# Moving two gate/up product groups behind the last projection, and re-assigning one accumulator bank of the experts' outputs

### What is the reference?

```python
x = x + xattn0(layernorm(x), ctx, pos)          # 32 heads of 8, rotary
# ffn0, on n = layernorm(x):
h   = n @ down_w + down_b
out = sum_e gate[e] * (gelu(gelu(h_masked_e) @ w1[e] + b1[e]) @ w2[e] + b2[e])   # top 2 of 8, 20 tiles of 128
out = out + 0.1 * shared(h)
x   = x + (out @ up_w + up_b) + (gelu(n) @ core_w + core_b)                        # core product
x = x + xattn1(layernorm(x), ctx, mask) @ Wo    # 16 heads of 128, 8 key heads
# ffn1, on n = layernorm(x) cast to fp8:
ff_gate, ff1 = n @ w_gating[0], n @ w_gating[1]   # 256 -> 1024 each
x = x + fp8(gelu(ff_gate) * ff1) @ w_linear       # 1024 -> 256
```

### What does the change do?

Four edits. Batch 1's core product is issued ahead of all its hidden pairs. The outputs of the experts rotate over banks 5, 3, 1, 4 in place of 5, 3, 1, 0, and the turned idle share takes bank 0 in place of bank 4. The gate and up products of batch 0's second block leave step 18 and stand behind the last projection, at the head of the gated stage. The filler there goes from ten products to six.

```diff
-        "w2": [5, 3, 1, 0], "idle_t": [4], "acc_t": [2],
+        "w2": [5, 3, 1, 4], "idle_t": [0], "acc_t": [2],
...
-    PAIRS, CORE = -(-len(ORDER) // 2), 3
+    PAIRS = -(-len(ORDER) // 2)
...
     def multiply(self, pe, vis):
         t, ps, sem = self.t, self.t.ps, self.t.sem
+        self.core(pe, 1)
         for p in range(self.PAIRS):
             self.hidden(pe, 1, p)
-            if p == self.CORE:
-                self.core(pe, 1)
...
-    EARLY_GATES = (16, 16, 18, 18)
+    EARLY_GATES = (16, 16)
...
-    NORM_FILL = 10
+    NORM_FILL = 6
...
     def multiply(self, pe):
         t = self.t
+        for i in range(2, 2 * self.BLOCKS):
+            self.spread(pe, 0, *divmod(i, 2))
         warm(pe, t, self.NORM_FILL)
         self.turn_x(pe, 1)
```

### Where does the old version spend its time?

How to read it: one execution, slowest core, us unless ns; L and a number is a source line. 1 busy time by engine, 2 the same in 40 slices (tenths; PEclk the granted TensorE clock), 3 DMA queues, 4 the chain that set the end, 5 groups by cost and what they waited for, 6 DMA issues and landing times.

```text
span 143.6 us, 3004 instructions; the slowest of 8 cores (142.3 to 143.6 us)
## 1 busy us (share of the span) xinstructions
PE 130.5 (91%) x1018; PEld 112.6 (78%) x1018; DVE 103.8 (72%) x270; ACT 93.2 (65%) x260; POOL 52.8 (37%) x110
## 2 busy tenths in 40 slices
PE   0698799999989989999998999999999999999791
PEld 0686446777889579898997889999999999989670
DVE  6719695976945957968867378997797799814981
ACT  4673975676899968789231458866666566756351
POOL 5680669899437824490001121312211303300100
PEclk9999999999999999999999999999999999999999
DMA  4649999999999700000000000000000000000002
GB/s 112 148 111 299 257 297 316 312 320 285 320 315 329 306 0 0 0 5 0 0 0 0 7 0 2 0 0 5 0 0 0 5 0 0 0 9 0 0 0 73
DMA packets 2847, 13.75 MB, mean 96 GB/s; under 512 B 784, under 2 KB 1552, under 8 KB 2192
## 3 DMA queue, kind: packets, MB, share of 16 engines
q1 hardware_dynamic: 2416, 13.55, 30.8%
q10 hardware_dynamic: 416, 0.02, 0.2%
HBM read 13.30 MB, written 0.26 MB: 94 GB/s over the span
## 4 chain that ended last, share of the span: by engine, by line
PE 69%; DVE 11%; ACT 8%; issue 4%; POOL 4%; DMA 3%; SPq 0%; POOLq 0%; DVEq 0%; ACTq 0%
PE bank L1453 10%; PE bank L1491 10%; PE bank L1464 5%; PE bank L1482 5%; PE bank L1121 5%; PE bank L1104 4%; PE bank L596 4%; ACT hidden L1196 3%; PE bank L1038 3%; DMA ctx<-in_ctx 3%; PE bank L1473 2%; PE bank L1382 2%; PE bank L1395 2%; PE bank L574 2%; PE bank L1749 2%
## 5 line engine op out<-in xcount | busy, mean ns | idle before, releaser
L1566 POOL TENSOR_TENSOR vision_probs<-vision_probs,vision_den 128x256 f32<-128x256 f32 x16 | 9.8, 610 | 29.2 <-DVE vision_den L1593 29.2
L1453 PEld LDWEIGHTS bank<-xt,vis 128*128 128x128 f32 x128 | 16.6, 191 | 1.8 <-ACT queries L1514 0.8
L1453 PE MATMUL bank<-xt,vis 128*128 128x128 f32 x128 | 17.0, 276 | 0.0
L1491 PE MATMUL bank<-vis,vision_mixed_t 128*128 128x256 f32 x64 | 16.3, 379 | 0.0
L378 POOL TENSOR_TENSOR ln_rstd<-ln_var,minus_half 128x1 f32<-128x1 f32 x6 | 3.4, 572 | 29.0 <-DVE ln_var L364 29.0
L1527 ACT ACTIVATE vision_probs<-vision_scores,vision_top 128x129 f32<-128x129 f32 x32 | 12.5, 394 | 2.4 <-DVE vision_top L1588 2.4
L953 DVE TENSOR_REDUCE top<-bank 128x4 f32<-128x512 f32 x16 | 10.9, 688 | 3.6 <-PE bank L574 3.4
L1491 PEld LDWEIGHTS bank<-vis,vision_mixed_t 128*128 128x128 f32 x64 | 12.2, 190 | 1.6
L690 ACT ACTIVATE probs_hi<-bank 128x512 f16<-128x512 f32 x16 | 9.6, 599 | 5.0 <-PE bank L596 5.0
L1520 ACT ACTIVATE vision_mixed_t<-bank 128x256 f32<-128x256 f32 x16 | 6.1, 382 | 10.2 <-PE bank L1482 10.2
L1196 ACT ACTIVATE hidden<-bank,bias 128x128 f32<-128x128 f32 x42 | 11.5, 392 | 1.6 <-PE bank L1104 1.5
(11 more groups left out here) (206 smaller groups left out, 331.9 us busy)
## 6 DMA issues: line engine op xcount, KB each, us to landing
vis<-in_vis SPq DMA_DIRECT2D x1, 4096.0 KB, 30.6
gated_raw<-in_gated SPq DMA_DIRECT2D x1, 3072.0 KB, 14.8
moe<-in_moe SPq DMA_DIRECT2D x2, 1344.0 KB, 12.6
vis<-in_vis SPq DMA_DIRECT2D x1, 1024.0 KB, 11.8
front<-in_front SPq DMA_DIRECT2D x3, 256.0 KB, 5.4
moe<-in_moe SPq DMA_DIRECT2D x1, 520.0 KB, 13.6
rows<-in_rows SPq DMA_DIRECT2D x1, 388.0 KB, 17.7
x<-in_x SPq DMA_DIRECT2D x1, 256.0 KB, 2.8
```

The lines of the kernel that those rows point to most:

```text
L1453: last = pe.matmul(o[:, r * P:(r + 1) * P], self.weight("wq", k * H1 + g * REP + r, P), self.xt[b][:, k * P:(k + 1) * P], start=k == 0, st ...
L1491: last = pe.matmul(o[:, 0:D], self.zt[s % self.NT][:, r * P:(r + 1) * P], self.weight("wo", g * REP + r, D), start=g == 0 and r == 0, stop ...
L1566: pool.tensor_tensor(p, p, self.den[:, s, :].unsqueeze(2).to_broadcast([P, REP, P]), ALU.mult).then_inc(sem("attention_ready"), 1)
```

### How fast was the old version?

| | |
|---|---|
| median of 3 runs | 145.51 us (145.31 to 145.62) |
| profiled execution | 145.37 us |
| its span, slowest core | 143.6 us (8 cores: 142.3 to 143.6) |
| PE busy | 130.5 us, 91% |
| ACT busy / DVE busy / POOL busy | 93.2 / 103.8 / 52.8 us |
| chain that ended last, by engine | PE 69%, DVE 11%, ACT 8%, issue 4%, POOL 4%, DMA 3% |
| granted TensorE clock, slowest core | 1.0 of full speed |

### What did the forecast say?

PE was taken to bound the kernel at both places. 0.9 us at the attention's end plus 0.3 us in the experts' stage, 1.2 us off 145.51, gave 144.3 us, range 143.9 to 144.9.

### Faster or slower?

Faster: a run takes 0.51% less time than it did.

The changed kernel takes 144.39 us (median of 8 runs, 144.25 to 144.74). The kernel before took 145.18 us in the same comparison (8 runs, 144.89 to 145.63). The ratio is 0.9949, with a 95% interval of 0.9935 to 0.9962: faster by 0.5%, or 0.74 us (the two medians differ by 0.79 us).

What follows compares the result with a forecast made beforehand.

Steps and rivals of the forecast that it cites:

- the move at the end of the attention: Attention's last steps: sixteen gate and up matmuls of step 18 go behind the last projection, ending the kernel 0.9 us sooner.
- the experts' stage: Experts' outputs: the new banks gain 0.3 us and the core product's move nothing, so 0.3 us in all.
- The hole: PE's time during the norm behind the last projection: 0.89 us of products plus six fillers, 2.3 us, still fit.
- The strongest way to the other side: ACT's later gate and up passes, or the core product's ACT hole, cost over 1.2 us: 145.9 us; slower 0.03.
- the other half of that fear: Experts' stage: the core product's ACT hole, without its return, comes onto the outputs' chain; part of the slower case, 0.03.
- together nothing: Core product ahead of the pairs: ACT's first batch 1 tile delayed 0.4 us, its 0.39 us middle wait removed.
- the 0.3 us for the banks: Fourth output takes bank 4, so PE's 0.40 us wait for ACT's last hidden tile goes; 0.3 us counted.
- the banks' term: Experts' outputs: the gain of 0.3 us counted from PE's 0.40 us wait on bank 0.
- a little behind: Experts' stage to the attention: PE nearly gapless, DVE keeps a little behind, so 0.3 us of the 0.4 counts.

### Why was the prediction right in its direction and too large in size?

The prediction gave 0.9 us to the move at the end of the attention and 0.3 us to the experts' stage, 1.2 us together; 0.74 us came. **That its 144.3 us lies so near the measured 144.39 us is in part luck.** It took the 1.2 us off 145.51, the median of three runs of the kernel before, and eight runs of that kernel gave 145.18. From there the same sum would have ended at 143.98 us: a starting point 0.33 us too high hid most of what was forecast in excess.

**The main cause is the move at the end of the attention.** The prediction took the sixteen gate and up matmuls (0.89 us) off the chain of PE that ends at the last residual, and put them where DVE and POOL compute the norm. This held. From the first query product to the last residual the kernel took 52.13 us before and 51.18 us after, and the rest to the last addition took 9.70 us both times. With the gated stage's edits alone the kernel took 144.40 us against 145.21 (ratio 0.9945); with them undone and the other edits kept it took 145.36 us, no faster than the kernel before (ratio 1.0004). The term was 0.9 us, and measured 0.95: the attention's last product of probabilities and values, which stood right behind the moved products, also went from 0.49 to 0.43 us, for a reason that is not shown.

**The hole held them, and not much more.** The prediction put 0.89 us of products and six fillers into it. PE then still waited 0.40 us for the norm; whether still fewer fillers would do was not tried. With ten fillers PE came late, and the stretch behind the last residual grew from 9.70 to 10.00 us.

**The strongest way to the other side did not come about at the end.** The fear was that ACT's three later passes over the moved products would come onto the chain of the norm. They ended at 132.22 us in the changed kernel's trace, and ACT then waited 1.04 us for batch 1's transposed input, where it had waited 2.42 us: it lost 1.38 us of idle time, for 1.3 forecast. It was the other half of that fear, the pause that the core product makes for ACT, that cost something.

**The step that failed is "together nothing" for the core product, and with it the 0.3 us for the banks.** The 0.3 us were to come from PE's wait of 0.40 us for ACT's last hidden tile, which ends when the fourth output takes bank 4 and not bank 0. For batch 1's core product (1.03 us of PE), now ahead of all hidden tiles, the prediction added up ACT's two pauses, a new one of about 0.4 us ahead of batch 1's tiles and an old one of 0.39 us in their middle, and found that ACT ends at the same time. For ACT's hidden tiles that is true (10.78 us behind the turn of batch 1, PE's transpose of that batch's input, before and 10.70 after). But between the two places stands ACT's tanh of batch 0, a small instruction on which DVE's gates wait. Before, the pause came behind the tanh, afterwards it came ahead of it. The tanh moved from 6.17 to 6.60 us behind the turn, and the delay went with DVE through the gates and the ranks to its first gather of an output (10.59 to 11.00 us). PE had lost its wait for ACT's last hidden tile, and found one of 0.54 us for that gather instead. From the turn to the first query product the stage took 22.79 us instead of 22.67, where 22.4 was forecast.

The runs that changed one of these things at a time show it:

| from the turn to the first query product, us | core product behind pair 4 | core product ahead |
|---|---|---|
| output banks 5, 3, 1, 0 | 22.67 | 22.78 |
| output banks 5, 3, 1, 4 | 22.38 | 22.79 |
| output banks 5, 3, 1, 4, tanh one pair earlier | not run | 22.39 |

With the core product alone put back the kernel took 143.91 us, in a comparison in which the kernel before took 145.36; with only ACT's tanh issued one pair earlier, and PE's list untouched, 143.98 us; with only the banks put back, 144.41 us. A bank is free for PE when DVE has gathered the output in it. With the core product ahead, the fourth output was gathered 13.08 us behind the turn under either rotation, and the eighth output, which takes its bank, started at 13.13 us. So the banks' term was sized right, at 0.29 us for 0.3, wherever DVE is not held up, and at nothing where it is. The forecast sum of 1.2 us fits the kernel with the core product put back (0.29 + 0.95 = 1.24 us by its trace). The changed kernel gave 0.74 us by the ratio and 0.83 us by the trace, because the core product's place cost the 0.41 us between 22.38 and 22.79.

**Which wait is short because another is long.** In the kernel before, DVE's first gather ended at 67.29 us (67.01 + 0.28), and PE, which began the fourth output's three tiles at 67.25 us, wanted the gather's bank only some 0.66 us later (six records at 0.11 us), at about 67.9. That was 0.6 us of slack, and 0.40 us of it came from the wait for ACT. In the changed kernel PE began the outputs at 65.47 us and wanted the same bank after seven tiles (14 records), at about 67.0 us, and the gather ended at 67.49. With the core product put back they met with 0.25 us to spare (67.57 and 67.32 us). With the tanh one pair earlier and with the core product put back the stage took the same (22.39 and 22.38 us), and in both PE started the eighth output at 12.72 us, just behind DVE's gather of the fourth; so the next thing in the way there is DVE. The prediction called DVE "a little behind" and charged it 0.1 us; it did not charge the delay that another edit of the same change gave it.

The Trainium skill, "TensorE: Matmul & The Clock Gate", section "Step-by-step: what each phase is for", says that only weight loads are pulled ahead and the matmuls stay in program order. The traces fit this: in the changed kernel PE ran no matmul while the fifth output waited 0.54 us for its bank. No run here tried another order.

### What carries over to other kernels?

Matmuls that depend only on finished operands belong behind the last product that somebody waits for, in a hole that filler now occupies, and the filler is shortened by as much; measure the hole first (here about 2.65 us from the last residual to PE's transpose of batch 1's input, and 0.30 us was lost when it was overfilled). When a pause of an engine moves, do not add up pauses at its last instruction only: ask which small instructions between the old place and the new one feed another engine. Removing a wait for one engine is worth only the distance to the next engine's wait for the same work, so both have to be read before it is priced.

### What did the runs show that was not expected?

The stretches repeat to 0.04 us over eight cores and over kernels, while the times of one kernel spread by 0.3 to 0.8 us, and with ten fillers by 2.1 us through one run of 146.66 us. Where edits act in separate stretches, differences of 0.1 us can be read from the traces and not from the times.

DVE's small gate steps are much longer while POOL is busy with its two additions (63.02 to 64.43 us in the changed kernel's trace). The timeline of the changed kernel, the first two of these steps for batch 0 and the same two for batch 1:

```profile
63.02 1.41 POOL L1229 TENSOR_TENSOR x_plus_bias<-x,ffn_bias 128x256 f32<-128x256 f32 x2
63.06 0.71 DVE L1342 TENSOR_SCALAR half<-rank 128x8 f32<-128x8 f32 x1 [1.63 <-ACT tanh L1202]
63.81 0.65 DVE L1343 TENSOR_SCALAR half<-half,tanh 128x8 f32<-128x8 f32 x1
...
68.18 0.16 DVE L1342 TENSOR_SCALAR half<-rank 128x8 f32<-128x8 f32 x1
68.38 0.23 DVE L1343 TENSOR_SCALAR half<-half,tanh 128x8 f32<-128x8 f32 x1
```

The same instructions on 128x8 took 0.71 and 0.65 us beside POOL, and 0.16 and 0.23 us alone. The Trainium skill, "SBUF — State Buffer", section "SBUF: two separate sides", describes a port pair that DVE and GpSimd share as an exclusive lock, held for the whole instruction, for DVE instructions in a two-port mode or with two inputs in SBUF. The trace agrees with it in these numbers, as each of POOL's two additions takes about 0.7 us, but not in every place: `gated_raw<-w_room,gated_raw` on DVE, with two inputs in SBUF, took 0.96 us (60.48 to 61.44 us) inside a POOL instruction shown from 60.07 to 61.96 us, and 0.95 us where POOL was not busy. POOL's spans are rough, and no run here moved POOL's work, so the cause is not shown. In the kernel before, the third and fourth step met POOL instead (0.57 and 0.66 us), so the change did not alter what this costs.
